# New orders of one iteration's operations on four engines, in a pipelined convolution and expert kernel

**Profile.** The page is one execution under the profiler, slowest core; times in us unless marked ns, Lnnn a source line. Parts: engine busy times, 40 slices in busy tenths (PEclk is TensorE's granted clock), DMA queues, the critical chain, the costliest instruction groups (busy, mean ns, idle before and its releaser), DMA issues.

```text
span 1452.0 us, 19812 instructions
## 1 busy us (share of the span) xinstructions
PE 1275.7 (88%) x6474; PEld 593.5 (41%) x6474; DVE 1155.3 (80%) x2573; ACT 581.7 (40%) x1094; POOL 688.9 (47%) x675
## 2 busy tenths in 40 slices
PE   2687899999999999999999999999999999877144
PEld 1333344444444444444444444444444444333133
DVE  2467788888888888888888889898888998864664
ACT  1333344444444444444444444444544444432210
POOL 1334445545555455455455455554554544433254
PEclk9899999999999999999999999999999999999557
DMA  2000022222122222211222221222222111113710
GB/s 51 15 15 16 15 59 59 58 59 57 46 59 58 59 59 59 50 46 40 56 59 58 59 58 45 59 59 59 59 59 52 37 43 44 44 44 96 153 28 15
DMA packets 208853, 74.97 MB, mean 52 GB/s; under 512 B 138574, under 2 KB 208270, under 8 KB 208750
## 3 DMA queue, kind: packets, MB, share of 16 engines
q1 hardware_dynamic: 207469, 72.10, 20.3%
q0 software_dynamic: 1024, 1.57, 0.4%
q10 hardware_dynamic: 256, 0.03, 0.0%
HBM read 22.84 MB, written 50.86 MB: 51 GB/s over the span
## 4 chain that ended last, share of the span: by engine, by line
PE 28%; issue 28%; POOL 27%; DVE 12%; ACT 3%; SPq 1%; DMA 0%; POOLq 0%; DVEq 0%; ACTq 0%
PE banks L1152 11%; PE banks L1253 7%; POOL hat_tiles L432 7%; PE banks L1126 4%; POOL hat L424 4%; POOL hat_tiles L424 4%; POOL hat L432 3%; DVE z_half L787 3%; PE banks L1242 3%; ACT pair_tiles L567 2%; POOL gate_part L455 2%; POOL gate_part L461 2%; POOL gate_part L464 1%; DVE rl L818 1%; POOL ln_mean L416 1%
## 5 line engine op out<-in xcount | busy, mean ns | idle before, releaser
L1152 PE MATMUL banks<-pair_tiles,conv_w 128*128 128x512 f32 x1260 | 617.0, 598 | 9.2 <-DVE pair_tiles L774 8.0
L787 DVE TENSOR_TENSOR z_half<-banks,pair_tiles 128x512 f32<-128x512 f32 x512 | 327.7, 682 | 79.5 <-PE banks L1242 79.3
L1152 PEld LDWEIGHTS banks<-pair_tiles,conv_w 128*128 128x128 f32 x1260 | 219.1, 192 | 159.6 <-issue 123.8
L1253 PE MATMUL banks<-z_half,expert_pair_w 128*64 128x512 f32 x1024 | 249.3, 605 | 4.1 <-DVE z_half L787 4.1
L432 POOL TENSOR_TENSOR hat<-hat,ln_rstd 128x1024 f32<-128x1024 f32 x64 | 121.8, 1903 | 208.5 <-DVE ln_rstd L755 208.5
L416 POOL TENSOR_TENSOR ln_mean<-ln_sum,one_over_c 128x16 f32<-128x16 f32 x128 | 28.3, 221 | 339.3 <-DVE ln_sum L734 339.3
L742 DVE TENSOR_REDUCE ln_var<-square 128x16 f32<-128x1024 f32 x128 | 155.1, 1212 | 19.4 <-ACT square L540 19.3
L1242 PE MATMUL banks<-gate_c,spread 128*128 128x512 bf16 x512 | 157.3, 383 | 10.1 <-DVE z_half L787 9.6
L567 ACT ACTIVATE pair_tiles<-banks 64x512 f32<-64x512 f32 x256 | 151.5, 592 | 23.4 <-PE banks L1126 14.8
L432 POOL TENSOR_TENSOR hat_tiles<-hat_tiles,ln_rstd 128x1024 f32<-128x1024 f32 x64 | 121.6, 1900 | 12.2 <-DVE ln_rstd L755 12.2
L540 ACT ACTIVATE square<-hat_tiles 128x1024 f32<-128x1024 f32 x64 | 67.6, 1057 | 148.9 <-POOL hat_tiles L424 145.1
(11 more groups left out here) (187 smaller groups left out, 1458.0 us busy)
## 6 DMA issues: line engine op xcount, KB each, us to landing
pair_tiles<-in_x SPq DMA_DIRECT2D x32, 512.0 KB, 5.3
out_x<-x_t SPq DMA_DIRECT2D x32, 512.0 KB, 3.3
kept_rows<-x_t SPq DMA_DIRECT2D x64, 256.0 KB, 5.2
kept_rows<-hat SPq DMA_DIRECT2D x64, 256.0 KB, 3.4
pair_tiles<-in_L_ffn_weight SPq DMA_DIRECT2D x1, 2080.0 KB
conv_w<-in_L_conv_W SPq DMA_DIRECT2D x4, 80.0 KB, 2.6
bias_rest<-in_L_ffn_expert_b ACTq DMA_DIRECT2D x16, 2.0 KB
conv_w<-in_L_conv_W SPq DMA_DIRECT2D x4, 64.0 KB, 2.5
```

The costliest lines, as they stand in the source:

```text
L787: nc.vector.tensor_tensor(z_half[(2 * k + p) % Z_BUFS][:, :], g_ps[p], halves(dup_c[n][p], k // EPAIRS), ALU.mult).then_inc(s_z, 1)
L1152: last = mm(conv_ps[l][:, :, lo:hi], conv_w[l][:, tap, :], src[:, :, lo + d:hi + d], start=(i == 0), stop=(i == len(SHIFTS) - 1))
L1253: mm(ffn_ps[hb][C * p:C * p + C, :], expert_pair_w[:, a, :], z_half[(2 * k + p) % Z_BUFS][:, :], start=False, stop=(a == EPAIRS - 1), skip ...
```

**Starting point.**

- time, median of 3 runs: 1452.87 us (1452.71 to 1453.18)
- profiled execution: time, span: 1453.71 us, 1452.0 us
- granted TensorE clock, mean over the span: 0.959
- TensorE matmul busy: 1275.7 us (88%)
- VectorE busy: 1155.3 us (80%)
- GpSimd busy: 688.9 us (47%)
- ScalarE busy: 581.7 us (40%)

**Task.**

```python
def conv(x, W):                                  # x: (8, 64, 128, 64), W: (9, 64, 64)
    rows = jnp.moveaxis(x, 1, 0)
    def step(carry, row):
        new = row + jax.nn.relu(conv1d_same(carry, W))
        return new, new
    _, outs = jax.lax.scan(step, rows[0], rows[1:])
    return jnp.moveaxis(jnp.concatenate([rows[0][None], outs]), 0, 1)

def ffn0(x, router_w, router_b, expert_w, expert_b):      # 8 experts, 2 for each token
    top_p, top_i = jax.lax.top_k(softmax(x @ router_w + router_b), 2)
    top_p = top_p / jnp.sum(top_p, axis=-1, keepdims=True)
    expert_out = jnp.einsum('bnd,edc->bnec', x, expert_w) + expert_b
    return jnp.einsum('bnk,bnkc->bnc', top_p, take(expert_out, top_i))

def ffn1(x, gate_w, gate_b, weight1, weight2):            # 32 experts, 8 tokens for each
    probs = softmax(x @ gate_w.T + gate_b, axis=tokens)
    vals, idx = jax.lax.top_k(probs.transpose(0, 2, 1), 8)
    # ... pool the chosen tokens, two products with gelu between, add the result back to them

x = x + conv(layernorm(x), L0_conv_W)
x = x + ffn0(layernorm(x), ...)
x = x + conv(layernorm(x), L1_conv_W)
x = x + ffn1(layernorm(x), ...)
```

**Modification.** The order of the operations of one iteration is new on TensorE, VectorE, ScalarE and GpSimd. The choice of two experts is one chain of vector operations; it becomes two functions, between which VectorE multiplies by gates (`scaled(6)`) and makes a carry row. Steps of a convolution are taken in other orders within their PSUM accumulation. ScalarE's `squares`, which all write one tile, now wait for the reader of the square issued just before in program order. The first gate spread of each half waits itself for the gates' copy, as it now comes before `ffn_bias`.

```diff
@@ -470,10 +459,10 @@
                 centre(3, t, par)
                 scale(1, t, par)
                 centre(2, t, par)
+                centre(0, t, par)
                 scale(3, t, par)
-                centre(0, t, par)
+                gates(t, par)
                 scale(2, t, par)
-                gates(t, par)
 
             all_iterations(iteration)
@@ -528,14 +517,17 @@
                     act.wait_ge(s_y_tr[l], 2 * q + hb + 1)
                     nc.scalar.activation(halves_rows(y_c[l], hb), turn_ps[hb], ACT.Copy).then_inc(s_y_c[l], 1)
 
+            previous = [None]
+
             def squares(l, t, par):
                 q, n = t - LN_LAG[l], (par - LN_LAG[l]) % 2
                 if not runs(q):
                     return
                 act.wait_ge(s_centred[l], q + 1)
-                other, last = squares_before(l, t)
-                if other is not None:
+                if previous[0] is not None:
+                    other, last = previous[0]
                     act.wait_ge(s_var[other], last + 1)
+                previous[0] = (l, q)
 
                 nc.scalar.activation(square[:, :, :], ln_out(l, n), ACT.Square, scale=C ** -0.5
                                      ).then_inc(s_square[l], 1)
@@ -637,25 +629,25 @@
                                              accum_out=early_sum[:, n, b:b + 1]).then_inc(s_early_sum, 1)
 
             def iteration(t, par):
-                early_sums(t)
                 deviation(0, t, par)
                 gate_evac(t, par)
+                squares(1, t, par)
                 y_evac(1, L_CONV1, t, par)
-                squares(1, t, par)
+                deviation(1, t, par)
                 y_evac(0, L_CONV0, t, par)
-                deviation(1, t, par)
                 squares(3, t, par)
+                dup_evac(0, t, par)
                 deviation(3, t, par)
+                dup_evac(1, t, par)
                 squares(2, t, par)
-                dup_evac(0, t, par)
-                dup_evac(1, t, par)
+                route_evac(t, par)
                 deviation(2, t, par)
-                route_evac(t, par)
-                squares(0, t, par)
                 hat3_evac(t, par)
+                early_sums(t)
                 second_share(t, par)
                 logit_evac(t, par)
                 ffn_evac(t, par)
+                squares(0, t, par)
 
             all_iterations(iteration)
-            def choose_two(t, par):
+            def choose(part, t, par):
...
-                count = [0]
+                count = [10 * part]
...
+                if part == 0:
+                    dve.wait_ge(s_route, q + 1)
+                    wait(dve, s_gate_part, q)
+                    by_column = turn_ps[1].rearrange("p (f x c e) -> p x c f e", f=2, x=2, c=4)
+                    for hb in range(2):
+                        v.tensor_tensor(lg[:, half[hb], :].rearrange("p (i f) e -> p i f e", f=2),
+                                        by_column[:, hb, :, :, 0:N_E],
+                                        router_bias[:, :].unsqueeze(1).unsqueeze(1).to_broadcast([P, 4, 2, N_E]), ALU.add
+                                        ).then_inc(s_route_sb, 1)
+                    dve.wait_ge(s_route_sb, 2 * (q + 1))
+                    first_max(lg, rs[0], first)
+                else:
+                    step(lambda a: v.scalar_tensor_tensor(out=lg2[:, a, :], in0=first[:, a, :], scalar=-BIG, in1=lg[:, a, :],
+                                                          op0=ALU.mult, op1=ALU.add))
+                    first_max(lg2, rs[1], second)
+                    v.tensor_tensor(rs[4][:, :], rs[1][:, :], rs[0][:, :], ALU.subtract).then_inc(s_diff, 1)
+
+            def choose_first(t, par):
+                choose(0, t, par)
+
+            def choose_second(t, par):
+                choose(1, t, par)
@@ -938,37 +938,38 @@
                         token_ids(early_done, n, early_pos[:, n, :, :], early_id[:, :, :], early_id[:, :, :])
 
             def iteration(t, par):
-                sums_of_squares(0, t, par)
                 add_x3(t, par)
                 add_x2(t, par)
+                sums_of_squares(0, t, par)
                 add_x1(t, par)
                 sums(1, t, par)
                 inverse(0, t, par)
+                sums(3, t, par)
+                sums(2, t, par)
                 scaled(0, t, par)
-                sums(3, t, par)
+                sums_of_squares(1, t, par)
                 scaled(1, t, par)
-                sums_of_squares(1, t, par)
+                inverse(1, t, par)
+                scaled(2, t, par)
+                sums(0, t, par)
+                carry_row(1, 0, L_CONV1, t, par)
+                sums_of_squares(3, t, par)
+                scaled(3, t, par)
+                carry_row(0, 0, L_CONV0, t, par)
+                scaled(4, t, par)
+                inverse(3, t, par)
                 early_maxima(t)
                 early_ids(t)
-                scaled(2, t, par)
-                carry_row(0, 0, L_CONV0, t, par)
-                inverse(1, t, par)
-                sums(2, t, par)
-                scaled(3, t, par)
-                sums_of_squares(3, t, par)
-                carry_row(1, 0, L_CONV1, t, par)
-                scaled(4, t, par)
-                inverse(3, t, par)
                 sums_of_squares(2, t, par)
                 scaled(5, t, par)
+                choose_first(t, par)
+                scaled(6, t, par)
+                carry_row(1, 1, L_CONV1, t, par)
+                choose_second(t, par)
+                scaled(7, t, par)
+                shares(t, par)
+                inverse(2, t, par)
                 carry_row(0, 1, L_CONV0, t, par)
-                inverse(2, t, par)
-                scaled(6, t, par)
-                sums(0, t, par)
-                scaled(7, t, par)
-                choose_two(t, par)
-                shares(t, par)
-                carry_row(1, 1, L_CONV1, t, par)
 
             all_iterations(iteration)
@@ -1234,6 +1235,8 @@
                 if not runs(q):
                     return
                 hb, a = k // EPAIRS, k % EPAIRS
+                if a == 0:
+                    pe.wait_ge(s_gate_c, 2 * q + hb + 1)
                 for p in range(2):
                     at = p * N_E + 2 * a
                     sel = spread[:, at:at + 2, :].rearrange("r e c -> r (e c)")
@@ -1290,53 +1293,50 @@
                     last[p].then_inc(s_logit, 1)
 
             def iteration(t, par):
-
-                q = t - (L_LOGIT + 1)
-                if runs(q):
-                    reader[0], reader[1] = (s_logit_sb, q + 1), (s_logit_sb, q + 1)
-                conv(0, 0, (0, 1), t, par)
                 carry_turn(1, s_x3, t, par)
+                conv(1, 0, (0,), t, par)
+                ffn_turn(t, par)
+                conv(1, 0, (1,), t, par)
+                carry_turn(0, s_x1, t, par)
+                conv(0, 0, (0,), t, par)
+                conv(1, 0, (2,), t, par)
                 conv(0, 0, (2,), t, par)
-                ffn_turn(t, par)
+                gate_turn(t, par)
+                conv(1, 0, (3,), t, par)
+                conv(0, 0, (1,), t, par)
+                gate_spread(0, t, par)
+                y_turn(1, L_CONV1, t, par)
                 conv(0, 0, (3,), t, par)
-                carry_turn(0, s_x1, t, par)
-                conv(0, 0, (4,), t, par)
-                gate_turn(t, par)
-                conv(1, 0, (0,), t, par)
                 ffn_bias(t, par)
-                gate_spread(0, t, par)
-                conv(1, 0, (1,), t, par)
-                y_turn(1, L_CONV1, t, par)
                 gate_spread(1, t, par)
-                conv(1, 0, (2,), t, par)
                 y_turn(0, L_CONV0, t, par)
+                conv(1, 0, (4,), t, par)
+                gate_spread(2, t, par)
                 expert(0, t, par)
                 expert(1, t, par)
-                gate_spread(2, t, par)
-                conv(1, 0, (3, 4), t, par)
                 gate_spread(3, t, par)
-                conv(0, 1, (0, 1, 2), t, par)
+                dup_turn(t, par)
+                conv(0, 0, (4,), t, par)
+                conv(1, 1, (0, 1), t, par)
+                gate_spread(4, t, par)
                 expert(2, t, par)
                 expert(3, t, par)
-                gate_spread(4, t, par)
-                dup_turn(t, par)
-                conv(0, 1, (3,), t, par)
+                expert(4, t, par)
+                route(t, par)
                 gate_spread(5, t, par)
-                conv(0, 1, (4,), t, par)
-                conv(1, 1, (0,), t, par)
-                expert(4, t, par)
-                expert(5, t, par)
-                gate_spread(6, t, par)
-                route(t, par)
-                conv(1, 1, (1,), t, par)
-                gate_spread(7, t, par)
+                conv(1, 1, (3,), t, par)
                 route_turn(t, par)
                 conv(1, 1, (2,), t, par)
+                conv(0, 1, (0, 1), t, par)
```

(22 more changed lines are left out.)

**Outcome.** New time over old: 0.9327, so faster.

The kernel after takes 1355.41 us (median of 4 runs, 1353.51 to 1356.3) against 1452.98 us: a ratio of 0.9327, with a 95% interval from 0.9311 to 0.9343.

A forecast was written before the change was run, and what follows sets the result against it. The prediction took TensorE to bound the kernel: about 1.6 us saved in each of 31 full iterations, 50 us, less some 4 us for early maxima, giving 1406 us, 8 times in 10 between 1388 and 1430.

The forecast's parts named there:

- TensorE as the bound, with about 37 us of work that stays: One steady iteration of 39.04 us: TensorE's groups follow almost without a gap, and its work of about 37 us stays.
- The gain of 1.6 us an iteration: Full iterations: walking the new lists finds operands ready before TensorE asks, saving about 1.6 us in each of 31.
- the avoidable late starts: TensorE's late starts in one iteration, estimated at 1.8 to 2.1 us in all, which a new order can win.
- the wait for the router logits: TensorE's second half of hat3 transposes starts 1.05 us after the first, where a half needs 0.60.
- the carry transposes behind two conv steps: TensorE's carry transposes follow two conv steps after 2.09 us; about 0.3 us lost to VectorE's carry row.
- The 4 us taken off for the early maxima: Iterations in which the early maxima fill VectorE: some 4 us taken off the 50 us saved.
- this idle: VectorE before sums_of_squares(2): new idle of about 1 us behind both dup evacuations, for which TensorE does not wait.
- VectorE's stall behind GpSimd: VectorE's comparison loses 2.1 us until GpSimd's 1.90 us multiply ends; should go, with scale(3) finished before choose_first.
- Filling and draining left alone: Start and end of the pipeline: the prediction left them alone and counted savings only in full iterations.
- The count: About 1.6 us saved in each of 31 full iterations, 50 us, less some 4 us for the early maxima.
- The way to slower: One operand 1.5 us later than walked, likely conv taps, adds 1 us net an iteration: about 1480 us; slower 0.07.

**Why the prediction was wrong in size, and right in its direction.**

**The main cause.** The kernel is faster, 1355.4 us against 1453.0, mainly because TensorE, whose work fills an iteration, no longer starts late in it. A full iteration fell from 39.04 to 36.70 us, which is two thirds of the gain; the rest is in the filling and draining of the pipeline. From 200 to 1100 us the trace lists 11.1 us of matmuls waiting for other engines in the kernel before and none in the kernel after; most of the gain is in late starts that the trace does not list as waits, and shows in the distances between starts below. That such a wait counts about in full was shown in both directions with one of them, the transposes of layer norm 3's normalised pair (hat3), whose second half waits until VectorE has read the router logits. Moving these transposes behind two conv steps, in a variant of the kernel before, took a wait of 0.62 us away and an iteration from 38.50 to 37.82 us; moving them back to where they wait, in the kernel after, put 0.77 us in and took it from 36.70 to 37.38, and the kernel from 1355.4 to 1383.4 us. The granted clock was 1.00 from 200 to 1100 us in both kernels.

**TensorE as the bound, with about 37 us of work that stays: right.** The iteration came out at 36.70 us. Distances between starts give what each kind costs in one iteration, with the wait of whatever follows it. The right column is from the kernel after with one GpSimd operation moved, whose iteration is also 36.70 us and whose records are complete:

| TensorE, us an iteration | before | new lists |
|---|---|---|
| 20 conv steps | 18.17 | 16.92 |
| seven tiles of transposes, and those of the router logits | 7.63 | 6.64 |
| 8 expert products | 7.48 | 7.33 |
| 8 gate spreads | 3.56 | 3.75 |
| gate transposes, bias, router, logits | 2.20 | 2.06 |
| sum | 39.04 | 36.70 |

**The gain of 1.6 us an iteration: too small, 2.34.** The prediction held the avoidable late starts to be 1.8 to 2.1 us and took 1.6 of it. It measured them against the lengths of groups, though groups overlap in TensorE and their cost is the distance between starts: a conv step was priced at 2.70/3 = 0.90 us and half of the hat3 transposes at 0.60. By starts a step cost 0.84 us in the kernel before already, two steps in 1.68:

```profile
739.70 1.84 PE L1152 MATMUL banks<-pair_tiles,conv_w 128*128 128x504 f32 x4
741.38 0.59 PE L1242 MATMUL banks<-gate_c,spread 128*128 128x512 bf16 x2
```

Half of the hat3 transposes cost 0.44 us by starts, so that the wait for the router logits was about 0.6 us and not 0.45, and the carry transposes behind two conv steps came 0.4 us late and not 0.3. Small delays of 0.1 to 0.3 us, which the trace lists as no wait at all, were part of the gain.

**The 4 us taken off for the early maxima: wrong sign.** The kernel before had itself lengthened two iterations to 40.16 us there; in the kernel after they take 36.70 like the rest, a gain of 3.46 each, though VectorE does two operations of 1.50 us for them. VectorE timeline of such an iteration after the change:

```profile
1059.15 1.50 DVE L886 MAX8 logits<-logits 128x8 f32<-128x1288 f32 x1
...
1060.82 1.50 DVE L892 FIND_INDEX8 early_pos<-logits 128x8 uint32<-128x1288 f32 x1
```

The new order puts them directly ahead of layer norm 2's sum of squares. There VectorE otherwise idles 1.70 us for ScalarE's squares, in 14 of the iterations from 200 to 1100 us. The prediction had foreseen this idle, at about 1 us, and that TensorE would not wait for it; it did not count that the searches for the early maxima stand in it.

```profile
657.23 1.22 DVE L734 TENSOR_REDUCE ln_var<-square 128x16 f32<-128x1024 f32 x1 [1.70 <-ACT square L532]
```

**VectorE's stall behind GpSimd: right that it goes, and right not to make it the sum.** The first comparison of the choice of experts took 2.47 us and takes 0.35, as GpSimd is idle then, waiting for the shares, as forecast. This stall was the strongest rival for the cause, as 2.1 us an iteration is close to the 2.34 won. Taking most of it (1.73 us) out of the kernel before, by swapping two GpSimd operations, brought 0.54 us an iteration and 1437.8 us. Putting 0.74 us of it back into the kernel after left 36.70 us and 1357.0 us; a stall of the full 2.1 us was not tried there.

The Trainium skill, in "SBUF — State Buffer", section "Who interferes with whom", says: "A DVE instruction with two SBUF inputs contends with a GpSimd instruction that reads SBUF". It calls the port pair that the two share "an exclusive lock". The trace agrees: the comparison reads two SBUF tiles, and its two halves ended with two 1.90 us operations of GpSimd in the kernel before, while a pair of gate products, which read one operand from PSUM, took its usual 1.28 us beside such a multiply in the kernel after.

**Filling and draining left alone: the largest miss.** 22.6 us came from the time to the first stored pair and 10.8 us from the last four intervals, a third of the gain. The prediction gave the fill nothing, without a reason; it walked only a full iteration. While the pipeline fills, the operations on pairs that have not come so far are absent from the lists, and TensorE waits for results: the waits of its matmuls add up to 44.1 us in the 161 us up to 181 before, and to 29.7 us in the 138 us up to 158 after. The waits for gate parts (4.6 us) and their copy (2.7) are gone from that list. The granted clock was 0.94 in both stretches. Swapping the two GpSimd operations brought 1.8 us of the fill (first pair at 178.96 us instead of 180.78), and starting the next pair's layer norm earlier on top of it 4.3. The rest of the 22.6, and the drain, were not taken apart.

**The count.** 31 full iterations at 1.6 us less 4 gave 46 us. If these were the 31 intervals between the 32 stores, four of them belong to the drain, and the forecast held 6.4 of its 10.8 us. The result is 65.3 us in 27 full intervals, 22.6 in the fill, 10.8 in the drain and 0.3 in the tail, of the profiled runs.

**The way to slower: its sum did not add up.** An operand late by 1.5 us more than foreseen was said to add 1 us net an iteration; taken from a gain of 1.6 it leaves 0.1. Nothing of the kind came: no conv step is listed as waiting in the full iterations.

**What stays open.** Of the 2.34 us an iteration, 0.54 were shown to go with GpSimd's order and 0.68 with the place of the hat3 transposes. The other 1.12 were not tried singly. The trace of the variant with both shows about 0.28 us ahead of transposes that need a hat which GpSimd scales, 0.3 around the gate transposes and their bias, 0.15 in four groups of experts instead of three, and 0.1 ahead of the carry transposes: 0.83 in all, argued from one iteration, not tested; the other 0.3 us were not located. Dividing the choice in two was not tried by itself either.

**What to carry to other kernels.**

Price an order by the engine that is busy without pause: take its work as distances between starts in the longest undisturbed runs, and treat the rest of the iteration as waits that an order may remove, the small delays too. A stall on an engine with slack is worth only what it delays the bound engine, so ask which of its starts moves. In a software pipeline, walk a filling and a draining iteration as well as a full one, and change lists of several engines together: here one old list among new ones cost 2092 us, against 1453 with all of them old.

**What the runs showed of the hardware and was not expected.**

Lists that don't fit cost much more than a sum of single waits: with TensorE's old list alone among the new ones, an iteration took 58 to 61 us against 39.04 with all lists old and 36.70 with all new. Some of this loss is clock: TensorE was granted 0.88 on average from 300 to 1500 us, between its levels of 1.2 and 2.4 GHz, where the kernels before and after had 1.00 from 200 to 1100 us. In the 4 us behind a wait of 3.70 us the granted clock was 0.69, and three conv steps, whose group lasts 2.70 us at the full clock, took 4.04:

```profile
1030.09 4.04 PE L1153 MATMUL banks<-pair_tiles,conv_w 128*128 128x512 f32 x6 [3.70 <-DVE pair_tiles L766]
```

How much of the loss is clock and how much is waiting was not taken apart.

The two halves of VectorE's comparison were held one after the other, each by another GpSimd operation. The VectorE timeline of the kernel before, cut between the halves (718.55 to 719), gives the first alone:

```profile
718.60 0.61 DVE L818 TENSOR_TENSOR rl<-rl,rs 128x64 f32<-128x64 f32 x1
```

It ends at 719.21 us, 0.08 behind the subtraction that GpSimd began at 717.23 (1.90 us); the second half then lasts until 721.07, 0.08 behind the multiply that GpSimd began at 719.09 (1.90 us). In the kernel after, every half takes 0.21 to 0.22 us, 128 in all; GpSimd sits idle beside those at 733.87 us.
